# Which operand of the expert gate-and-up product is held and which streams, in a macaron block on one core

## The chip, the cores and the metric

The kernel runs on 1 core of one Trainium2 chip. The metric is the device time of one execution in microseconds (us), median of several runs. Inputs, weights and all arithmetic are fp32.

## The reference

A block of three sublayers over 4096 tokens of 256 numbers: half a feed-forward layer with routed experts, attention (local in segments of 64 tokens, and global over the segments' means), and half the same feed-forward layer again. Each sublayer reads the layer-normed input and adds its answer. What the change touches is the expert part, here cut from the reference:

```python
logits = xf @ gate_weight.T                      # 32 experts
...
_, topk_idx = jax.lax.top_k(masked, TOP_K)       # 6 experts for each token
...
combine = jnp.zeros((T, E)).at[jnp.arange(T)[:, None], topk_idx].add(tw)

def expert_step(acc, inp):
    gu, dn, c = inp
    g = xf @ gu[:I].T                            # I = 128
    u = xf @ gu[I:].T
    o = jax.nn.silu(g) * u @ dn.T
    return (acc + c[:, None] * o, None)
...
x = x + 0.5 * ffn(layernorm(x))
x = x + attention(layernorm(x))
x = x + 0.5 * ffn(layernorm(x))
```

## The kernel before

The program runs each feed-forward layer in three parts. The first routes the tokens: each token's row, with its routing weights and the places its answers go to, is written by GpSimd's indirect DMAs to the DRAM table dispatch_rows, once for each of its 6 experts, so that rows of one expert lie together. The second is the expert stage. The third sums the six answers of a token. Routing of the second layer runs beside the attention.

The expert stage works through NB = 224 blocks of 128 rows. A small table in SBUF (itab) names for each block its expert and its first row in the DRAM table. All experts' weights stay in SBUF: wgu (gate and up, two halves c of the contraction of 256, 256 columns for each expert) and wdn (down, 256 columns for each expert). Expert numbers are only known at run time, so an engine that picks weights reads the number from itab into a register, and its instruction's address is worked out from it.

Block n goes through these steps; the loop of each engine is written out by hand, four blocks to an iteration, as a function step(n, q), and semaphores tie the engines together:

- SyncE loads 128 rows to blk (line 485).
- TensorE transposes the rows' two halves into PSUM (tx, line 782). ScalarE copies them to xbt (xt_copy, line 1218): x with its 256 numbers on the partitions.
- ScalarE copies the expert's gate and up weights from wgu to the buffer staged (stage, line 1226; the trace shows the buffer as ans, in whose memory it lies). Its register load is at line 1237.
- TensorE makes gate and up (line 791 and the lines behind it; the trace shows all products with the helper's line 669). The held operand (the first after the output in mm) is the staged weights, 128 x 128, and what streams is xbt, 128 columns: two halves of the output times two halves of the contraction are four products. The result has the hidden number on the partitions and the tokens in the columns.
- ScalarE takes the silu of the gate half to sg (line 1232). VectorE multiplies it with the up half to hb (line 1665).
- TensorE makes the down product (line 803): hb is held, and the expert's 256 columns of wdn stream. The expert's number comes from a register loaded at line 808. Tokens are on the partitions again.
- VectorE multiplies the rows with their routing weights to yb (line 1674). The weight and the destination of each row were picked by two operations with the block's expert (pick, line 1654), and didx holds the destination (line 1671).
- GpSimd writes the rows by an indirect DMA to the table answers (line 630).

In one step TensorE does, in this order, gate and up of block n, down of block n - 2, and the transposes of block n + 2. ScalarE does the silu of block n, then the copies of block n + 2 (x and weights). VectorE does the product of block n, the weighting of block n - 2, and the picks of block n + 2. PSUM holds 2 banks for the transposes, 4 for gate and up (GU + q), and 2 for down.

The operand order is that of this helper, and the held operand is its second argument:

```python
def mm(out_, lhs, rhs, start=True, stop=True):
    return nc.tensor.matmul(out_, lhs, rhs, start=start, stop=stop)
```

In rows of the trace a product reads as ps<-streaming,held: ps<-xbt,ans is gate and up, ps<-wdn,hb is down, and ps<-ident,blk is a transpose, where the identity streams and the rows are held.

Of the kernel before, what the change touches and what calls it, by code (L numbers as in the profile page):

```python
# [10 lines left out]
ALU = mybir.AluOpType  # L11
# [98 lines left out]
def build(nc, x_in, gate_t, gate_bias, wgu_in, wdn_in, wsg_in, wsu_in, wsd_in,  # L110
          wi_l, bi_l, wo_l, bo_l, wi_g, bi_g, wo_g, bo_g, out):
    ctx = ExitStack()
    with ctx:
# [3 lines left out]
        def sem(name):  # L117
# [80 lines left out]
        xbt = sb("xbt", [P, 2, D])  # L198
        sg = sb("sg", [P, 2, I])
        hb = sb("hb", [P, 2, I])  # L200
        yb = sb("yb", [P, 4, D])
        picked = sb("picked", [P, 2, E])
        wcol = sb("wcol", [P, 4])
# [29 lines left out]
        staged = flat[:, E * E + 4 * P:E * E + 4 * P + 2 * KC * 2 * I].rearrange(  # L233
            "p (j c i) -> p j c i", j=2, c=KC)
        at = [0]

        def share(*shape):
# [90 lines left out]
        class ExpertSems:  # L328
            def __init__(self, n):
                self.n = n  # L330
                s = lambda name: sem(f"{name}_{n}")
                self.cnt = s("tb_diag")
                self.bc = s("tb_bc")
                self.tab = s("tb_tab")
                self.ld = [s(f"ex_ld{q}") for q in range(4)]
                self.tx = s("ex_tx")
                self.xt = s("ex_xt")
                self.pick = s("ex_pick")
                self.staged = s("ex_staged")
                self.gu = s("ex_gu")  # L340
                self.sg = s("ex_sg")
                self.h = s("ex_h")
                self.d = s("ex_d")
# [426 lines left out]
        TX, GU, DN = 0, 2, 6  # L770

        def pe_experts(pe, s):

            expert = [pe.alloc_register(f"expert{j}_{s.n}") for j in range(2)]
            pe.wait_ge(s.tab, 1)
            pe.wait_ge(ld_exp, 16 * 3 * (NT // 2))

            def tx(n, q):

                pe.wait_ge(s.ld[q], 16 * (n // 4 + 1) if isinstance(n, int) else n * 4 + (16 - 4 * q))  # L780
                for c in range(KC):
                    m = pe.transpose(ps[:, TX + q % 2, c * P:(c + 1) * P], blk[:, q, c * P:(c + 1) * P], ident[:])  # L782
                m.then_inc(s.tx, 1)

            def step(n, q, m=None):
                j = q % 2
                if m is None or n < NB:
                    pe.wait_ge(s.staged, n + 1)  # L790
                    pe.wait_ge(s.xt, n + 1)

                    for half in range(2):
                        for c in range(KC):
                            g = mm(ps[:, GU + q, half * P:(half + 1) * P],
                                   staged[:, j, c, half * I:(half + 1) * I],
                                   xbt[:, j, c * P:(c + 1) * P], start=(c == 0), stop=(c == KC - 1))
                    g.then_inc(s.gu, 1)
                if m is None or n >= 2:
                    e = pe.snap(expert[j], min_val=0, max_val=E - 1)  # L800
                    pe.wait_ge(s.h, n - 1)
                    positive(pe, s.y, n - 3)
                    mm(ps[:, DN + j, 0:D], hb[:, j, :], wdn[:, bass.ds(e * D, D)]).then_inc(s.d, 1)
                if m is None or n + 2 < NB:
# [409 lines left out]
        def act_experts(act, s):  # L1214
            def xt_copy(n, j):
                act.wait_ge(s.tx, n + 1)
                positive(act, s.gu, n - 1)
                act.copy(xbt[:, j, :], ps[:, TX + j, 0:D]).then_inc(s.xt, 1)  # L1218

            expert = [act.alloc_register(f"staged_expert{j}_{s.n}") for j in range(2)]  # L1220
# [7 lines left out]
            def step(n, q, m=None):  # L1228
                j = q % 2
                act.wait_ge(s.gu, n + 1)  # L1230
                positive(act, s.h, n - 1)
                act.activation(sg[:, j, :], ps[:, GU + q, 0:P], ACT.Silu).then_inc(s.sg, 1)  # L1232
                if m is None or n + 2 < NB:
                    xt_copy(n + 2, j)
                    stage(n + 2, j)
                if m is None or n + 3 < NB:
                    act.reg_load(expert[1 - j], itab[0:1, bass.ds(n + 3, 1)])

            act.wait_ge(s.tab, 1)
            act.wait_ge(ld_exp, 16 * 3 * (NT // 2))  # L1240
            for j in range(2):
                act.reg_load(expert[j], itab[0:1, j:j + 1])
            xt_copy(0, 0)
            stage(0, 0)
            xt_copy(1, 1)
            stage(1, 1)
            act.reg_load(expert[0], itab[0:1, 2:3])
            for n in range(4):
                step(n, n, m=0)
            with act.Fori(1, NB // 4 - 1) as g:  # L1250
                for q in range(4):
                    step(g * 4 + q, q)
            for n in range(NB - 4, NB):
                step(n, n % 4, m=0)

        def act_combine(act, s):
            def body(i, j):
# [385 lines left out]
        def v_experts(v, st, s):  # L1643
# [3 lines left out]
            def pick(n, q):  # L1647

                v.wait_ge(s.ld[q], 16 * (n // 4 + 1) if isinstance(n, int) else n * 4 + (16 - 4 * q))

                positive(v, s.pick, n * 2)
                positive(v, s.y, n - 3)
# [428 lines left out]
```

## Time and profile before

| what | value |
|---|---|
| median of 3 runs | 1514.9 us (1507.53 to 1518.98) |
| profiled execution, its own time | 1517.9 us |
| its span in the trace | 1515.9 us |
| TensorE busy | 1317.7 us (87%) |
| VectorE busy | 1098.0 us (72%) |
| ScalarE busy | 796.0 us (53%) |
| GpSimd busy | 926.3 us (61%) |
| mean granted TensorE clock | 0.901 |

PE is TensorE's products, PEld its weight loads, DVE is VectorE, ACT ScalarE, POOL GpSimd, SP SyncE. The span is what the trace covers; the execution's own time has some 2 us around it. Busy time is the sum of an engine's records. Those of TensorE overlap, and the ends of its products are modelled, so its pace is read from starts and not from durations. An fp32 product appears as two records with a weight load each, a transpose as one. The granted clock is a share of 2.4 GHz: 1.00 is the 2.4 GHz level, 0.50 is 1.2 GHz.

### The profile page before, as it was taken

To read this page: it belongs to the slowest core of one execution; us is meant where nothing else is said; L and a number is where in the kernel's file an instruction comes from. 1 tells how busy PE (TensorE), PEld (TensorE's weight loads), DVE (VectorE), ACT (ScalarE), POOL (GpSimd) and SP (SyncE) were. 2 spreads that over 40 slices of the span, in tenths; PEclk is the share of its full clock that TensorE was granted. 3 is DMA by queue.
4 is the path that set the end of the run, shared out by engine and by line. 5 is a ranking of instruction groups with operands and counts; after the bars stand their busy time and mean duration, and the time that the engine had idled before them with its cause. 6 is when DMAs were issued, how large, how long until landed. Compare 5 with 4: busy or idle time off the path is not lost. (4 is left out here: it accounts for less than half of the span.)

```text
span 1515.9 us, 52087 instructions
## 1 busy us (share of the span) xinstructions
PE 1317.7 (87%) x11024; PEld 1160.6 (77%) x11025; DVE 1098.0 (72%) x5500; ACT 796.0 (53%) x2312; POOL 926.3 (61%) x981
## 2 busy tenths in 40 slices
PE   6877762799999999789989999952999999999896
PEld 5766651799999999678766767742999999999895
DVE  6776554588887888577478888873777777777686
ACT  3433330577777777300466666721777777777110
POOL 3777777466666666432027676775666666666687
PEclk8777775899999999899799999955999999999998
DMA  9963333465565555496013333433565556554799
GB/s 314 404 257 128 128 130 126 152 185 187 183 187 180 184 185 172 140 323 234 2 47 134 132 129 126 147 142 120 176 189 186 184 179 187 179 185 139 249 313 325
DMA packets 156144, 275.48 MB, mean 182 GB/s; under 512 B 29094, under 2 KB 108475, under 8 KB 156096
## 3 DMA queue, kind: packets, MB, share of 16 engines
q1 hardware_dynamic: 112000, 157.39, 33.6%
q0 software_dynamic: 39936, 113.33, 20.3%
q10 hardware_dynamic: 4160, 4.19, 0.8%
q8 instruction: 21, 0.34, 0.1%
q14 instruction: 27, 0.22, 0.0%
HBM read 147.90 MB, written 135.27 MB: 187 GB/s over the span
## 5 line engine op out<-in xcount | busy, mean ns | idle before, releaser
L630 POOL DMA_INDIRECT answers<-yb,didx x448 | 440.6, 983 | 281.4 <-issue 198.2
L669 PE MATMUL ps<-xbt,ans 128*128 128x128 f32 x3584 | 476.4, 276 | 0.2
L669 PEld LDWEIGHTS ps<-xbt,ans 128*128 128x128 f32 x3584 | 438.1, 193 | 1.6 <-issue 0.8
L1218 ACT COPY xbt<-ps 128x256 f32<-128x256 f32 x448 | 166.9, 372 | 220.7 <-PE ps L782 219.1
L614 POOL DMA_INDIRECT dispatch_rows<-blk,idx x192 | 190.9, 995 | 144.9 <-issue 129.7
L1654 DVE SCALAR_TENSOR_TENSOR picked<-iota_e,etab,blk 128x32 f32<-128x32 f32 x896 | 190.5, 250 | 121.8 <-DVE yb L1674 79.7
L1226 ACT COPY ans<-wgu 128x512 f32 x448 | 278.5, 622 | 0.0
L669 PE MATMUL ps<-wdn,hb 128*128 x896 | 267.8, 381 | 1.4 <-DVE yb L1674 1.3
L590 POOL DMA_INDIRECT dispatch_rows<-blk,idx x192 | 187.5, 976 | 76.9 <-issue 75.0
L1674 DVE TENSOR_SCALAR yb<-ps,wcol 128x256 f32<-128x256 f32 x448 | 216.2, 483 | 0.5 <-PE ps L669 0.5
L782 PE MATMUL ps<-ident,blk 128*128 128x128 f32 x896 | 172.7, 275 | 37.1 <-DMA blk<-dispatch_rows 36.7
L782 PEld LDWEIGHTS ps<-ident,blk 128*128 128x128 f32 x896 | 126.7, 142 | 82.5 <-issue 36.9
L1665 DVE TENSOR_TENSOR hb<-ps,sg 128x128 f32<-128x128 f32 x448 | 130.2, 291 | 52.5 <-ACT sg L1232 22.9
L669 PEld LDWEIGHTS ps<-wdn,hb 128*128 128x128 f32 x896 | 136.0, 192 | 2.9 <-issue 2.9
L1232 ACT ACTIVATE sg<-ps 128x128 f32<-128x128 f32 x448 | 124.4, 278 | 20.8 <-PE ps L669 13.0
L669 PE MATMUL ps<-wsd,hsh 128*128 128x256 f32 x256 | 91.6, 508 | 5.2 <-DVE hsh L1783 4.4
L1334 ACT ACTIVATE ans<-ps,nmax 128x64 f32<-128x64 f32 x256 | 76.4, 322 | 29.1 <-DVE nmax L1883 28.9
L1671 DVE TENSOR_TENSOR didx<-dcol,ans 128x1 int32<-128x1 f32 x448 | 73.3, 164 | 4.8 <-DMA answers<-yb,didx 2.7
L669 PEld LDWEIGHTS ps<-wsd,hsh 128*128 128x128 f32 x256 | 62.1, 260 | 18.5 <-DVE hsh L1783 4.8
L1654 DVE DVE_READ_ACCUMULATOR picked<-iota_e,etab,blk 128x1 f32 x896 | 74.3, 83 | 0.0
L669 PEld LDWEIGHTS ps<-xnt,wsgu 128*128 128x128 f32 x512 | 65.8, 207 | 1.9
L669 PEld LDWEIGHTS ps<-blk,wsgu 128*128 128x128 f32 x512 | 63.4, 196 | 4.6 <-DMA blk<-normed_transposed 3.1
(216 smaller groups left out, 1891.8 us busy)
## 6 DMA issues: line engine op xcount, KB each, us to landing
blk<-dispatch_rows SPq DMA_DIRECT2D x448, 160.0 KB
ans<-answers SPq DMA_DIRECT2D x54, 512.0 KB, 4.4
ans<-answers SPq DMA_DIRECT2D x54, 256.0 KB, 4.3
wgu<-in_gate_up SPq DMA_DIRECT2D x32, 256.0 KB
answers<-yb,didx POOLq DMA_INDIRECT x448
dispatch_rows<-blk,idx POOLq DMA_INDIRECT x384
dispatch_rows<-padt SPq DMA_DIRECT2D x32, 160.0 KB
yb<-answers SPq DMA_DIRECT2D x10, 512.0 KB, 5.2
```

Of the source, the lines that this page charges most:

```text
L590: pool.indirect_dma_start(out=rows_dram, out_offset=bass.IndirectOffsetOnAxis(ap=idx[:, q, k:k + 1], axis=0), in_=rows[:, q, :], in_offset ...
L614: pool.indirect_dma_start(out=rows_dram, out_offset=bass.IndirectOffsetOnAxis(ap=idx[:, q, k:k + 1], axis=0), in_=rows[:, q, :], in_offset ...
L630: pool.indirect_dma_start(out=answers_dram, out_offset=bass.IndirectOffsetOnAxis(ap=didx[:, q:q + 1], axis=0), in_=yb[:, q, :], in_offset= ...
L669: return nc.tensor.matmul(out_, lhs, rhs, start=start, stop=stop)
L782: m = pe.transpose(ps[:, TX + q % 2, c * P:(c + 1) * P], blk[:, q, c * P:(c + 1) * P], ident[:])
L1218: act.copy(xbt[:, j, :], ps[:, TX + j, 0:D]).then_inc(s.xt, 1)
L1226: act.copy(staged[:, j, :, :], wgu[:, :, bass.ds(e * (2 * I), 2 * I)]).then_inc(s.staged, 1)
L1232: act.activation(sg[:, j, :], ps[:, GU + q, 0:P], ACT.Silu).then_inc(s.sg, 1)
L1334: a = act.activation(ssub[:, at_, :], ps[:, r, c * SEG:(c + 1) * SEG], ACT.Exp, bias=nmax[:, h:h + 1], scale=float(HDL) ** -0.5, accum_out ...
L1654: v.scalar_tensor_tensor(out=picked[:, k, :], in0=iota_e[:], scalar=etab[:, bass.ds(n, 1)], in1=blk[:, q, col:col + E], op0=ALU.is_equal, ...
L1665: v.tensor_tensor(hb[:, j, :], ps[:, GU + q, P:2 * P], sg[:, j, :], ALU.mult).then_inc(s.h, 1)
L1674: v.tensor_scalar(yb[:, k, :], ps[:, DN + j, 0:D], wcol[:, k:k + 1], None, ALU.mult).then_inc(s.y, 1)
```

## The change

Gate and up swap their operands. The block's x (xbt) is held and the expert's 256 columns of wgu stream, straight from the resident weights: two products of 256 columns (one for each half of the contraction) into columns 0 to 255 of one bank. The tokens are then on the partitions. The copy of the weights, its buffer and its semaphore are gone, and so is ScalarE's register load.

The hidden tile has to be turned for the down product: TensorE transposes hb into one of two PSUM banks (HT, line 816 of the kernel after), and ScalarE copies it to the new tile hbt, which the down product then holds. With the tokens on the partitions, VectorE multiplies with the routing weight in the same operation as with the up half, and the last operation becomes a plain copy to yb. Gate and up now have 2 banks, since 2 of the 4 go to the turned tile. TensorE keeps two register pairs, now and old: the expert's number is loaded once for gate and up, a block ahead, and moved on for the down product.

The order in a step is now, on TensorE: gate and up of n, down of n - 2, turning of n - 1, transposes of n + 2; on ScalarE: silu of n, copy of the turned tile of n - 1, copy of x of n + 2.

```diff
-                    pe.wait_ge(s.staged, n + 1)
                     pe.wait_ge(s.xt, n + 1)
-                    for half in range(2):
-                        for c in range(KC):
-                            g = mm(ps[:, GU + q, half * P:(half + 1) * P],
-                                   staged[:, j, c, half * I:(half + 1) * I],
-                                   xbt[:, j, c * P:(c + 1) * P], start=(c == 0), stop=(c == KC - 1))
+                    for c in range(KC):
+                        g = mm(ps[:, GU + j, 0:2 * I], xbt[:, j, c * P:(c + 1) * P],
+                               wgu[:, c, bass.ds(e * (2 * I), 2 * I)], start=(c == 0), stop=(c == KC - 1))
                     g.then_inc(s.gu, 1)
+                if m is None or n + 1 < NB:
+                    pe.reg_mov(old[1 - j], now[1 - j])
+                    pe.reg_load(now[1 - j], itab[0:1, bass.ds(n + 1, 1)])
...
                 if m is None or n >= 2:
-                    e = pe.snap(expert[j], min_val=0, max_val=E - 1)
-                    pe.wait_ge(s.h, n - 1)
+                    e2 = pe.snap(old[j], min_val=0, max_val=E - 1)
+                    pe.wait_ge(s.hts, n - 1)
                     positive(pe, s.y, n - 3)
-                    mm(ps[:, DN + j, 0:D], hb[:, j, :], wdn[:, bass.ds(e * D, D)]).then_inc(s.d, 1)
+                    mm(ps[:, DN + j, 0:D], hbt[:, j, :], wdn[:, bass.ds(e2 * D, D)]).then_inc(s.d, 1)
+                if m is None or 1 <= n < NB + 1:
+                    pe.wait_ge(s.h, n)
+                    pe.transpose(ps[:, HT + 1 - j, 0:P], hb[:, 1 - j, :], ident[:]).then_inc(s.ht, 1)
...
-                if m is None or 1 <= n < NB + 1:
-                    pe.reg_load(expert[1 - j], itab[0:1, bass.ds(n - 1, 1)])
...
-            def stage(n, j):
-                e = act.snap(expert[j], min_val=0, max_val=E - 1)
-                positive(act, s.gu, n - 1)
-                act.copy(staged[:, j, :, :], wgu[:, :, bass.ds(e * (2 * I), 2 * I)]).then_inc(s.staged, 1)
...
+                if m is None or n >= 1:
+                    act.wait_ge(s.ht, n)
+                    positive(act, s.d, n - 2)
+                    act.copy(hbt[:, 1 - j, :], ps[:, HT + 1 - j, 0:P]).then_inc(s.hts, 1)
                 if m is None or n + 2 < NB:
                     xt_copy(n + 2, j)
-                    stage(n + 2, j)
...
-                    positive(v, s.d, n - 1)
-                    v.tensor_tensor(hb[:, j, :], ps[:, GU + q, P:2 * P], sg[:, j, :], ALU.mult).then_inc(s.h, 1)
+                    positive(v, s.ht, n - 1)
+                    v.wait_ge(s.pick, n * 2 + 2)
+                    v.scalar_tensor_tensor(out=hb[:, j, :], in0=ps[:, GU + j, I:2 * I],
+                                           scalar=wcol[:, q:q + 1], in1=sg[:, j, :],
+                                           op0=ALU.mult, op1=ALU.mult).then_inc(s.h, 1)
...
-                    v.wait_ge(s.pick, n * 2 - 2)
-                    v.tensor_scalar(yb[:, k, :], ps[:, DN + j, 0:D], wcol[:, k:k + 1], None, ALU.mult).then_inc(s.y, 1)
+                    v.tensor_copy(yb[:, k, :], ps[:, DN + j, 0:D]).then_inc(s.y, 1)
```

TensorE in the expert loop before, one block (the third of four in an iteration); ISA and TENSOR_LOAD are work of its sequencer on registers:

```order
L669 MATMUL ps<-xbt,ans 128x128 [waits ex_xt_0,ex_staged_0]
L669 MATMUL ps<-xbt,ans 128x128 x3
L669 ISA [waits ex_y_0,ex_h_0]
L669 MATMUL ps<-wdn,hb 128x256
L780 ISA
L782 MATMUL ps<-ident,blk 128x128 [waits ex_ld0_0]
L782 MATMUL ps<-ident,blk 128x128
L808 ISA
L808 TENSOR_LOAD itab
```

The same block in the loop after:

```order
L669 ISA [waits ex_xt_0]
L669 MATMUL ps<-wgu,xbt 128x256
L669 ISA
L669 MATMUL ps<-wgu,xbt 128x256
L803 ISA
L804 TENSOR_LOAD itab
L669 ISA [waits ex_y_0,ex_hts_0]
L669 MATMUL ps<-wdn,hbt 128x256
L816 MATMUL ps<-ident,hb 128x128 [waits ex_h_0]
L785 ISA
L787 MATMUL ps<-ident,blk 128x128 [waits ex_ld0_0]
L787 MATMUL ps<-ident,blk 128x128
```

Four products became two, a transpose of hb was added behind the down product, and the register load moved from the end of the block to the place before the down product, which now waits for the turned copy (ex_hts).

ScalarE in the same loop, one block, before:

```order
L1232 ACTIVATE sg<-ps 128x128 [waits ex_h_0,ex_gu_0]
L1216 REGISTER_ALU
L1218 COPY xbt<-ps 128x256 [waits ex_gu_0,ex_tx_0]
L1226 ISA [waits ex_gu_0]
L1226 COPY ans<-wgu 128x512
L1237 ISA
L1237 TENSOR_LOAD itab
```

And after:

```order
L1235 ACTIVATE sg<-ps 128x128 [waits ex_h_0,ex_gu_0]
L1239 COPY hbt<-ps 128x128 [waits ex_d_0,ex_ht_0]
L1227 REGISTER_ALU
L1229 COPY xbt<-ps 128x256 [waits ex_gu_0,ex_tx_0]
```

The copy of the weights and the register load are gone, and the copy of the turned tile stands between the silu and the copy of x.

## Rows read from the trace of the kernel before

**Rows 1.** The page: busy time by engine; TensorE's granted clock in 40 slices.

```profile
PE 1317.7 (87%) x11024; PEld 1160.6 (77%) x11025; DVE 1098.0 (72%) x5500; ACT 796.0 (53%) x2312; POOL 926.3 (61%) x981
...
PEclk8777775899999999899799999955999999999998
```

**Rows 2.** Busy time in the two expert stages, first line is the columns.

```profile
core 0: us, PE busy (x) PEld busy (x) DVE busy (x) ACT busy (x) POOL busy (x), PEclk, DMA share, GB/s
...
275.00:622.00 347.00, 346.86 (x2681) 323.84 (x2679) 279.29 (x1554) 260.04 (x669) 216.38 (x220) 1.00 0.57 177
...
1055.00:1405.00 350.00, 349.15 (x2689) 325.80 (x2690) 274.18 (x1564) 262.48 (x673) 217.54 (x222) 0.99 0.58 178
```

**Rows 3.** Timeline of TensorE, two blocks: start, duration, engine, line, operation, tiles, count.

```profile
440.28 1.06 PE L669 MATMUL ps<-xbt,ans 128*128 128x128 f32 x8
441.17 0.60 PE L669 MATMUL ps<-wdn,hb 128*128 x2
441.61 0.38 PE L782 MATMUL ps<-ident,blk 128*128 128x128 f32 x2
441.82 1.06 PE L669 MATMUL ps<-xbt,ans 128*128 128x128 f32 x8
442.72 0.60 PE L669 MATMUL ps<-wdn,hb 128*128 x2
443.15 0.38 PE L782 MATMUL ps<-ident,blk 128*128 128x128 f32 x2
```

**Rows 4.** Timeline of TensorE: gate and up of two blocks, seven blocks apart.

```profile
281.06 1.06 PE L669 MATMUL ps<-xbt,ans 128*128 128x128 f32 x8
...
291.88 0.39 PE L669 MATMUL ps<-xbt,ans 128*128 128x128 f32 x2
```

**Rows 5.** Timeline, TensorE's weight loads behind the down product's start.

```profile
441.39 0.36 PEld L782 LDWEIGHTS ps<-ident,blk 128*128 128x128 f32 x2
...
442.61 0.30 PEld L669 LDWEIGHTS ps<-wdn,hb 128*128 128x128 f32 x2
```

**Rows 6.** Timeline, ScalarE in the same block.

```profile
440.48 0.37 ACT L1218 COPY xbt<-ps 128x256 f32<-128x256 f32 x1 [0.38 <-PE ps L782]
...
440.75 0.62 ACT L1226 COPY ans<-wgu 128x512 f32 x1
...
441.37 0.28 ACT L1232 ACTIVATE sg<-ps 128x128 f32<-128x128 f32 x1
```

**Rows 7.** Timeline, VectorE in the same block.

```profile
440.33 0.29 DVE L1665 TENSOR_TENSOR hb<-ps,sg 128x128 f32<-128x128 f32 x1
...
440.79 0.48 DVE L1674 TENSOR_SCALAR yb<-ps,wcol 128x256 f32<-128x256 f32 x1
...
441.47 0.25 DVE L1654 SCALAR_TENSOR_TENSOR picked<-iota_e,etab,blk 128x32 f32<-128x32 f32 x1 [0.20 <-DVE yb L1674]
...
441.88 0.29 DVE L1665 TENSOR_TENSOR hb<-ps,sg 128x128 f32<-128x128 f32 x1
```

**Rows 8.** Line 808, TensorE's register load: duration ns min/median/max, first and last start.

```profile
L808 PEldq TENSOR_LOAD <-itab x448: 296/312/618, 275.8 to 1402.8; - x150
```

**Rows 9.** Groups by line: busy us, mean ns of one, idle before them.

```profile
L782 PE MATMUL ps<-ident,blk 128*128 128x128 f32 x896 | 172.7, 275 | 37.1 <-DMA blk<-dispatch_rows 36.7 <-ACT xbt L1218 0.5
...
L1783 DVE TENSOR_TENSOR hsh<-ssg,ps 128x256 f32<-128x256 f32 x32 | 13.2, 414 | 5.6 <-ACT ssg L1260 5.4
...
L1789 DVE SCALAR_TENSOR_TENSOR xres<-ps,xres 128x256 f32 x24 | 10.1, 419 | 10.8 <-POOL xres L651 10.8
```

**Rows 10.** Timeline, TensorE's weight loads of the last three down products.

```profile
1402.30 0.30 PEld L669 LDWEIGHTS ps<-wdn,hb 128*128 128x128 f32 x2
1402.78 0.30 PEld L669 LDWEIGHTS ps<-wdn,hb 128*128 128x128 f32 x2 [0.18 <-issue]
1404.13 0.30 PEld L669 LDWEIGHTS ps<-wdn,hb 128*128 128x128 f32 x2 [1.05 <-issue]
```

**Rows 11.** Timeline, the first weight load of gate and up in the second stage.

```profile
1055.61 1.78 PEld L669 LDWEIGHTS ps<-xbt,ans 128*128 128x128 f32 x8 [0.24 <-ACT ans L1226]
```

More of the change, by code:

```diff
@@ L200, in build @@
         hb = sb("hb", [P, 2, I])
+        hbt = sb("hbt", [P, 2, I])
         yb = sb("yb", [P, 4, D])
@@ L338, in __init__ @@
                 self.pick = s("ex_pick")
-                self.staged = s("ex_staged")
                 self.gu = s("ex_gu")
@@ L342, in __init__ @@
                 self.h = s("ex_h")
+                self.ht = s("ex_ht")
+                self.hts = s("ex_hts")
                 self.d = s("ex_d")
@@ L768, in pe_table @@
             m.then_inc(s.bc, 1)
-        TX, GU, DN = 0, 2, 6
+        TX, GU, HT, DN = 0, 2, 4, 6
         def pe_experts(pe, s):
-            expert = [pe.alloc_register(f"expert{j}_{s.n}") for j in range(2)]
+            now = [pe.alloc_register(f"expert_now{j}_{s.n}") for j in range(2)]
+            old = [pe.alloc_register(f"expert_old{j}_{s.n}") for j in range(2)]
             pe.wait_ge(s.tab, 1)
             pe.wait_ge(ld_exp, 16 * 3 * (NT // 2))
+            pe.reg_load(now[0], itab[0:1, 0:1])
+            pe.reg_mov(now[1], 0)
+            pe.reg_mov(old[0], 0)
+            pe.reg_mov(old[1], 0)
             def tx(n, q):
@@ L789, in step @@
                 if m is None or n < NB:
-                    pe.wait_ge(s.staged, n + 1)
+                    e = pe.snap(now[j], min_val=0, max_val=E - 1)
                     pe.wait_ge(s.xt, n + 1)
-                    for half in range(2):
-                        for c in range(KC):
-                            g = mm(ps[:, GU + q, half * P:(half + 1) * P],
-                                   staged[:, j, c, half * I:(half + 1) * I],
-                                   xbt[:, j, c * P:(c + 1) * P], start=(c == 0), stop=(c == KC - 1))
-                    g.then_inc(s.gu, 1)
+                    for c in range(KC):
+                        g = mm(ps[:, GU + j, 0:2 * I], xbt[:, j, c * P:(c + 1) * P],
+                               wgu[:, c, bass.ds(e * (2 * I), 2 * I)], start=(c == 0), stop=(c == KC - 1))
+                    g.then_inc(s.gu, 1)
+                if m is None or n + 1 < NB:
+                    pe.reg_mov(old[1 - j], now[1 - j])
+                    pe.reg_load(now[1 - j], itab[0:1, bass.ds(n + 1, 1)])
+                elif n + 1 == NB:
+                    pe.reg_mov(old[1 - j], now[1 - j])
                 if m is None or n >= 2:
-                    e = pe.snap(expert[j], min_val=0, max_val=E - 1)
-                    pe.wait_ge(s.h, n - 1)
+                    e2 = pe.snap(old[j], min_val=0, max_val=E - 1)
+                    pe.wait_ge(s.hts, n - 1)
                     positive(pe, s.y, n - 3)
-                    mm(ps[:, DN + j, 0:D], hb[:, j, :], wdn[:, bass.ds(e * D, D)]).then_inc(s.d, 1)
+                    mm(ps[:, DN + j, 0:D], hbt[:, j, :], wdn[:, bass.ds(e2 * D, D)]).then_inc(s.d, 1)
+                if m is None or 1 <= n < NB + 1:
+                    pe.wait_ge(s.h, n)
+                    pe.transpose(ps[:, HT + 1 - j, 0:P], hb[:, 1 - j, :], ident[:]).then_inc(s.ht, 1)
                 if m is None or n + 2 < NB:
                     tx(n + 2, (q + 2) % 4)
-                if m is None or 1 <= n < NB + 1:
-                    pe.reg_load(expert[1 - j], itab[0:1, bass.ds(n - 1, 1)])
             tx(0, 0)
@@ L1218, in xt_copy, with step @@
                 act.copy(xbt[:, j, :], ps[:, TX + j, 0:D]).then_inc(s.xt, 1)
-            expert = [act.alloc_register(f"staged_expert{j}_{s.n}") for j in range(2)]
-            def stage(n, j):
-                e = act.snap(expert[j], min_val=0, max_val=E - 1)
-                positive(act, s.gu, n - 1)
-                act.copy(staged[:, j, :, :], wgu[:, :, bass.ds(e * (2 * I), 2 * I)]).then_inc(s.staged, 1)
[L1228 to L1232, printed above, removed]
+            def step(n, j, m=None):
+                if m is None or n < NB:
+                    act.wait_ge(s.gu, n + 1)
+                    positive(act, s.h, n - 1)
+                    act.activation(sg[:, j, :], ps[:, GU + j, 0:I], ACT.Silu).then_inc(s.sg, 1)
+                if m is None or n >= 1:
+                    act.wait_ge(s.ht, n)
+                    positive(act, s.d, n - 2)
+                    act.copy(hbt[:, 1 - j, :], ps[:, HT + 1 - j, 0:P]).then_inc(s.hts, 1)
                 if m is None or n + 2 < NB:
                     xt_copy(n + 2, j)
-                    stage(n + 2, j)
[L1236 to L1242, printed above, removed]
             xt_copy(0, 0)
-            stage(0, 0)
             xt_copy(1, 1)
[L1246 to L1254, printed above, removed]
+            step(0, 0, m=0)
+            step(1, 1, m=0)
+            step(2, 0, m=0)
+            step(3, 1, m=0)
+            with act.Fori(2, NB // 2 - 1) as pair:
+                step(pair * 2, 0)
+                step(pair * 2 + 1, 1)
+            for n in range(NB - 2, NB + 1):
+                step(n, n % 2, m=0)
         def act_combine(act, s):
@@ L1651, in pick @@
                 positive(v, s.pick, n * 2)
-                positive(v, s.y, n - 3)
+                positive(v, s.h, n - 3)
                 for k, (col, out_) in enumerate(((COL_W, wcol), (COL_DEST, dcol))):
```

2 lines of the change are left out of this document (removed).

## The prediction

> **What bounds the kernel now.** I read the page's table by engine first, then the stretches by stage, then the timeline of the expert loop, and last the single lines of that loop. The page says that TensorE is busy for 87% of the span, and the row of its clock shows 9 (90% or more) through two long stretches [rows 1]. Those are the two expert stages, 275 to 622 us and 1055 to 1405 us. The table of stretches gives TensorE 346.86 of 347 us and 349.15 of 350 us there, at a granted clock of 1.00 and 0.99 (the 2.4 GHz level), against some 79% for VectorE and 75% for ScalarE [rows 2]. A busy TensorE alone proves little, since its records overlap. The proof is the beat: the starts of the gate-and-up products at 281.06 and 291.88 us are 7 blocks apart [rows 4], so one block takes 10.82 / 7 = 1.546 us. 448 blocks (224 in each pass) make 692.6 us of the 1515.9.
>
> The reader should split that beat into what the array spends on each kind of work. Records of fp32 products come two to a product of 128x128 or 128x256, records of transposes one to each. From start to start [rows 3]: 8 records of 128 columns take 0.89 us (0.111 each); 2 of 256 columns (the down product) take 0.44 and 0.43 us (0.2175 each); the 2 transposes take 0.21 and 0.22 us (0.108 each). 0.893 + 0.435 + 0.218 = 1.546: nothing is left over. The array never waits, and its time follows the columns that stream through it (128 or 256) and not the number of products. The other engines keep its beat: ScalarE's silu starts 0.20 us after the products' slot has ended (441.17 to 441.37) [rows 3, 6], and VectorE's round from one product with the up half to the next is 1.55 us (440.33 to 441.88) [rows 7].
>
> **The change part by part, for one block.**
>
> *Gate and up with x stationary.* Removed are 4 products of 128 columns, 8 records, 0.893 us. Added are 2 products of 256 columns (the contraction is still in two halves), 4 records. The down product is the same form with the same dynamic address, so 4 x 0.2175 = 0.870 us. Gain 0.023 us. The streamed columns are 512 before and 512 after; only the small cost of a record goes.
>
> *The hidden tile is turned back.* With tokens on the partitions, the hidden tile must be transposed for the down product. That is one more transpose on TensorE, priced from the pair in the loop: 0.22 / 2 = 0.108 us. It is not hidden by anything, since the array has no gap. Loss 0.108 us.
>
> TensorE's new beat is 0.870 + 0.435 + 0.108 + 0.218 = 1.631 us, 0.085 us more than now.
>
> *ScalarE.* It loses the copy of weights, 0.62 us, and gains a copy of 128 columns out of PSUM. The trace has no such copy; by the nearest rows it lies between the silu of the same shape, 0.28 us, and the copy of twice the width, 0.37 us [rows 6]. I take 0.28. Its block falls from 1.27 us to 0.93 us. That gives nothing back: it was under the beat already, and idle before the copy of x (0.38 us) [rows 6].
>
> *VectorE.* The product with the up half takes the routing weight along as a third factor, and the last operation becomes a plain copy. Between a two-operand and a three-operand operation of 256 columns the trace shows 414 and 419 ns [rows 9], so I take no difference for the first; for the second, 0.48 us is the upper bound [rows 7] and a gain of some 0.1 us the lower. The round can thus be 1.45 to 1.56 us, inside 1.631. It gives nothing: the engine waits a little more. With both of the new costs at their worst (0.05 us for the third factor) it is 1.60, still inside.
>
> *The longer chain.* After T, the end of a block's gate-and-up slot, the steps are now: silu from T + 0.20 to T + 0.48; VectorE's product done by T + 1.00 (441.17 to 442.17) [rows 3, 7]; its transpose in TensorE's order only at T + 0.435 + 0.108 + 0.218 + 0.870 + 0.435 = T + 2.07. Here 1.07 us are spare. The transpose ends its slot at T + 2.17, the copy runs from T + 2.37 to T + 2.65 (ScalarE has done the next silu at T + 2.11), and is seen 0.20 us later, at T + 2.85. The down product comes two beats after T, at T + 3.26. 0.4 us are spare. Behind that wait stand, in TensorE's row, the turning of the hidden tile, the two transposes of x and the next gate and up; so if the 0.4 us did not suffice, the whole beat would grow by the lack. The gate and up now has two PSUM banks instead of four. The writer of a bank comes two blocks later, behind a transpose that has waited for the reader, so no wait is added.
>
> *TensorE's register loads.* The load of the expert's number stood behind the transposes and was needed after the next gate and up, 0.89 us of array work later. Now it stands behind the gate and up, and is needed for the next one, with 0.435 + 0.108 + 0.218 = 0.76 us of array work between. A load takes 296 to 618 ns, median 312 [rows 8]. So it is covered. If the cover were gone, it would cost up to 0.31 us a block. That the sequencer can take a load and an address calculation between two down products is seen in the tail: the weight loads at 1402.30 and 1402.78 are 0.48 us apart where 0.435 is the array's own pace [rows 10]. Every gate-and-up product now has an address calculation of its own, two more a block, against six fewer queue entries (24 to 18), and the entries last longer.
>
> *The edges.* At the start the first product waited for the copied weights (the weight load at 1055.61 is released by that copy) [rows 11]; without it some 0.3 to 0.5 us are won. At the end the last block's chain has a transpose and a copy more: 0.11 + 0.20 + 0.28 + 0.20 = 0.8 us, partly beside a wait of 1.05 us that is there now [rows 10]. Twice a few tenths each way: I take 0, with bounds of -1 and +1.5 us.
>
> **Sum.** 448 x (-0.023 + 0.108) = +38.1 us. The profiled execution took 1517.9 us (span 1515.9), so the sum is 1556.0; that execution lies 3 us (0.2%) over the median of 1514.9, and for the median I forecast 1553 us, 2.5% slower.
>
> Two rules of the Trainium skill speak to this. The first row to see is that a transpose's record lasts 275 ns on average [rows 9] while its slot is 0.108 us [rows 3], because the next record starts before it ends. The Trainium skill (TensorE: Matmul & The Clock Gate, Part 4: PE-mode transpose) gives some 275 ns for a transpose in a kernel's context. By that price the sum would be 448 x (0.275 - 0.023) = +113 us, and the third rival below is that case; with the durations of the trace, start to start, it is +38 us. The other row is TensorE's weight loads, busy 323.84 of 347 us (93%) [rows 2]. The Trainium skill (Perfetto Trace Analysis, Identifying the Most-Contended Engine) takes that share, and not the products' own, as the measure of nearness to the limit. The change takes 3 of 12 loads out of a block, so by this it should gain; what that comes to is the first rival.
>
> **The rivals.**
>
> *Weight loads set the pace: not slower.* If each of 12 loads held the array for 1.546 / 12 = 0.129 us, 9 would take 1.16 us, and the bound would pass to VectorE's round, 1.53 to 1.55 us. The kernel would end at 1515 - 448 x 0.016 = 1508 us to 1515 us. It decides wherever a load costs more than the columns behind it. For it: the 93%. Against it: behind 2 loads of the down product pass 0.435 us, behind 2 of transposes 0.22 us [rows 3, 5]; equal loads, twice the time.
>
> *The sequencer runs dry.* The load or the wait for the copied hidden tile comes late, and the array idles in each block. Price 0 to 0.31 us a block, 448 x 0.31 = 139 us at most: 1553 to 1692 us. For it: the wait now stands ahead of all else that TensorE does in the block, and the spare time is only 0.4 us. Against it: the sequencer has not cost one gap in either stage [rows 2].
>
> *The turned tile isn't overlapped.* The transpose costs its record, 275 ns, as it waits on data made elsewhere: 0.167 us more a block, 1553 + 75 = 1628 us. Against it: the data is there 1 us before.
>
> **How the numbers follow.** Forecast 0.83, no gain or loss by the first rival 0.05, the sequencer 0.08, the transpose 0.04. The forecast's own bounds are 0.070 to 0.100 us a block and the edges: 1545 to 1562 us, and runs of this kernel spread by some 6 us. The range reaches into the sequencer's case: 1542 to 1590 us. About 1% is what a measurement tells from no change, 15 us; the forecast is well outside it. Faster 0.02, within 1% 0.05, slower 0.93.
>
> **What would show it.** TensorE still busy at 99% in two stages at clock 1.00, each longer by some 19 us (366 and 369); a beat of 1.63 us; 4 records of gate and up in 0.87 us; the new transpose's slot at 0.11 us; ScalarE down from 796 us to about 640 us without effect; the rest of the program unchanged. A beat of 1.55 or less would make it wrong, as would idle time of TensorE before the down product (the wait for the copied hidden tile) or a clock under 1.00 in these stages.

## The result and the profile after

The kernel after takes 1548.1 us (median of 9 runs, 1544.02 to 1551.10) against 1512.2 us (9 runs, 1505.83 to 1518.98) for the kernel before. The ratio is 1.0232, with a 95% interval of 1.0206 to 1.0259: slower, by some 35 us.

The page of after, busy time by engine, and then the table of stretches in the two expert stages (first line the columns):

```profile
PE 1342.4 (87%) x9680; PEld 1141.6 (74%) x9681; DVE 1075.0 (70%) x5500; ACT 649.6 (42%) x2311; POOL 924.0 (60%) x981
```

```profile
core 0: us, PE busy (x) PEld busy (x) DVE busy (x) ACT busy (x) POOL busy (x), PEclk, DMA share, GB/s
275.00:638.00 363.00, 363.00 (x2005) 317.22 (x2003) 262.51 (x1553) 187.54 (x668) 216.18 (x220) 1.00 0.55 169
...
1073.00:1436.00 363.00, 362.11 (x2015) 317.01 (x2014) 266.66 (x1542) 185.61 (x662) 218.55 (x223) 1.00 0.55 168
```

Against [rows 1, 2] the reader is to see four things. ScalarE has lost 146 us of work and the kernel is slower. TensorE has over 1300 records fewer and is still busy for 363.00 and 362.11 of 363 us. Its weight loads are down from 93% to 87% of the stage. The clock stands at 1.00 in both stages, where it was 1.00 and 0.99. The busy time alone does not show that the array has no gap: in experiment 5 it reads 299.94 of 300 us although the array waits in each block. The proof is in the pieces below.

The timeline of TensorE in after shows one block piece by piece (start, duration, engine, line, operation, tiles, count), and then two starts of gate and up, seven blocks apart:

```profile
450.76 0.59 PE L669 MATMUL ps<-wdn,hbt 128*128 x2
...
451.19 0.27 PE L816 MATMUL ps<-ident,hb 128*128 128x128 f32 x1
...
451.30 0.38 PE L787 MATMUL ps<-ident,blk 128*128 128x128 f32 x2
...
451.51 1.03 PE L669 MATMUL ps<-wgu,xbt 128*128 x4
...
452.38 0.59 PE L669 MATMUL ps<-wdn,hbt 128*128 x2
```

```profile
280.89 1.03 PE L669 MATMUL ps<-wgu,xbt 128*128 x4
...
292.26 1.03 PE L669 MATMUL ps<-wgu,xbt 128*128 x4
```

The beat, the time from one block to the next, is 11.37 / 7 = 1.624 us, where it was 1.546 [rows 4]. Its pieces, start to start: down 0.43, the turned tile 0.11, the two transposes 0.21, gate and up 0.87 us for 0.89 [rows 3]. They add up to 1.62, so nothing is left for a wait. 448 x (1.624 - 1.546) = 35 us, the whole of the measured difference. The profiled spans differ by less, 30.0 us (1545.9 against 1515.9); what is outside the expert stages is the same code and took some 5 us less in this execution (the table behind experiment 8 has both parts).

ScalarE and VectorE in the same block:

```profile
451.04 0.28 ACT L1235 ACTIVATE sg<-ps 128x128 f32<-128x128 f32 x1 [0.57 <-PE ps L669]
...
451.55 0.35 DVE L1665 SCALAR_TENSOR_TENSOR hb<-ps,wcol,sg 128x128 f32<-128x128 f32 x1 [0.56 <-PE ps L816]
451.57 0.27 ACT L1239 COPY hbt<-ps 128x128 f32<-128x128 f32 x1 [0.26 <-PE ps L816]
451.73 0.38 ACT L1229 COPY xbt<-ps 128x256 f32<-128x256 f32 x1
...
451.88 0.42 DVE L1675 COPY yb<-ps 128x256 f32<-128x256 f32 x1
...
452.17 0.41 PEld L669 LDWEIGHTS ps<-wdn,hbt 128*128 128x128 f32 x2
```

Both engines wait more than before [rows 6, 7]; VectorE idled 0.56 us ahead of its product. (The row puts that wait down to the turning at line 816. The operation waits for several semaphores, and the silu, which ended at 451.32, is the last that it needs: VectorE starts 0.23 us after it.) The copy of the turned tile ends at 451.84, and the weight load that needs it starts at 452.17, so this wait costs nothing here.

### The profile page after: what moved, and what is told of

Read it like the earlier page. It is cut to its first block and busy times, and to the rows that moved or that the text cites. A ratio compares the mean times of both kernels' runs of the same rounds, so it can differ in the third digit from the quotient of the medians.

```text
span 1545.9 us, 49304 instructions
## 1 busy us (share of the span) xinstructions
PE 1342.4 (87%) x9680; PEld 1141.6 (74%) x9681; DVE 1075.0 (70%) x5500; ACT 649.6 (42%) x2311; POOL 924.0 (60%) x981
## 5 line engine op out<-in xcount | busy, mean ns | idle before, releaser
L669 PE MATMUL ps<-wgu,xbt 128*128 x1792 | 464.2, 382 | 0.0
L669 PEld LDWEIGHTS ps<-wgu,xbt 128*128 128x128 f32 x1792 | 308.3, 192 | 23.2
L1665 DVE SCALAR_TENSOR_TENSOR hb<-ps,wcol,sg 128x128 f32<-128x128 f32 x448 | 157.2, 351 | 167.3 <-ACT sg L1235 99.0
L669 PE MATMUL ps<-wdn,hbt 128*128 x896 | 267.3, 380 | 1.8 <-ACT hbt L1239 1.8
L669 PEld LDWEIGHTS ps<-wdn,hbt 128*128 128x128 f32 x896 | 169.8, 190 | 26.3 <-issue 3.5
L1675 DVE COPY yb<-ps 128x256 f32<-128x256 f32 x448 | 187.0, 417 | 2.5 <-PE ps L669 2.5
L1239 ACT COPY hbt<-ps 128x128 f32<-128x128 f32 x448 | 118.8, 265 | 118.0 <-PE ps L816 118.0
L787 PEld LDWEIGHTS ps<-ident,blk 128*128 128x128 f32 x896 | 112.5, 142 | 72.1 <-DMA blk<-dispatch_rows 38.6
L816 PE MATMUL ps<-ident,hb 128*128 128x128 f32 x448 | 122.2, 273 | 0.0
L816 PEld LDWEIGHTS ps<-ident,hb 128*128 128x128 f32 x448 | 63.4, 141 | 11.5
```

The lines of the kernel that those rows point to most:

```text
L816: pe.transpose(ps[:, HT + 1 - j, 0:P], hb[:, 1 - j, :], ident[:]).then_inc(s.ht, 1)
L1239: act.copy(hbt[:, 1 - j, :], ps[:, HT + 1 - j, 0:P]).then_inc(s.hts, 1)
L1665: v.scalar_tensor_tensor(out=hb[:, j, :], in0=ps[:, GU + j, I:2 * I], scalar=wcol[:, q:q + 1], in1=sg[:, j, :], op0=ALU.mult, op1=ALU.mult ...
L1675: v.tensor_copy(yb[:, k, :], ps[:, DN + j, 0:D]).then_inc(s.y, 1)
```

## The experiments

Each is compared with the kernel before on the same chip; where it is compared with after, I subtract the two ratios (a hundredth is 15 us). The main theory: the array has no gap, so a block costs the sum of its records' slots (a slot is the time from one record's start to the next one's): 0.11 us for a record of 128 columns and 0.216 us for one of 256; the loss is the added transpose, 0.108 us, less 0.029 us for the four records saved. The rivals: weight loads set the pace; the longer chain or the sequencer makes the array wait; the streamed weights or VectorE's new operations cost.

**1. The swap alone, on the kernel before.** The turning is left out; the down product holds the unturned tile.

```diff
-                    for half in range(2):
-                        for c in range(KC):
-                            g = mm(ps[:, GU + q, half * P:(half + 1) * P],
-                                   staged[:, j, c, half * I:(half + 1) * I],
-                                   xbt[:, j, c * P:(c + 1) * P], start=(c == 0), stop=(c == KC - 1))
+                    for c in range(KC):
+                        g = mm(ps[:, GU + q, 0:2 * I], xbt[:, j, c * P:(c + 1) * P],
+                               staged[:, j, c, :], start=(c == 0), stop=(c == KC - 1))
```

> The kernel before with only the operands of gate and up swapped: x is held, 256 columns of the copied weights stream, two products for four. The turning of the hidden tile is left out, so the down product holds an unturned tile (its answer is another, its time the same). Theory (streamed columns plus a small cost of each record): beat 1.546 - 0.029 = 1.517 us, 448 x 0.029 = 13 us less, 1499 against 1512. Rival (weight loads pace the array): 8 loads for 12, the bound passes to VectorE's round, also some 1.53 us; it expects TensorE no longer at 99% busy. Rival (the swap itself costs, for instance by the streamed weights): slower than before by up to 35 us.

Measured: 1502.2 us, ratio 0.9924 (0.9896 to 0.9951), 11.5 us less; 13 were expected. The timeline of TensorE:

```profile
450.92 1.03 PE L669 MATMUL ps<-ans,xbt 128*128 128x256 f32 x4
451.79 0.59 PE L669 MATMUL ps<-wdn,hb 128*128 x2
452.22 0.38 PE L782 MATMUL ps<-ident,blk 128*128 128x128 f32 x2
452.44 1.03 PE L669 MATMUL ps<-ans,xbt 128*128 128x256 f32 x4
```

And two of its gate-and-up starts, seven blocks apart:

```profile
279.63 1.03 PE L669 MATMUL ps<-ans,xbt 128*128 128x256 f32 x4
...
290.24 1.03 PE L669 MATMUL ps<-ans,xbt 128*128 128x256 f32 x4
```

The beat is 10.61 / 7 = 1.516 us, and its pieces (0.87, 0.43 and 0.22 us) leave nothing for a wait. So the swap is itself a small gain, and with 8 loads for 12 the array is still the bound. A load that held the array for 0.129 us would have given 8 x 0.129 = 1.03 us, and the array would have idled; instead two loads go with 0.43 us in the down product and two with 0.22 us in the transposes. TensorE's busy time, 299.89 of 300 us between 300 and 600 us, was named as a sign ahead of the run, but it is a weak one, since a wait need not show in it (experiment 5).

**2. The transpose alone, on the kernel before.** Its result is read by nobody.

```diff
                     positive(pe, s.y, n - 3)
+                    pe.transpose(ps[:, TX + j, D:D + P], hb[:, j, :], ident[:])
                     mm(ps[:, DN + j, 0:D], hb[:, j, :], wdn[:, bass.ds(e * D, D)]).then_inc(s.d, 1)
```

> The kernel before with one transpose of the hidden tile added in each block ahead of the down product; nobody reads its result and nobody waits for it. Theory: the array has no gap, so the beat becomes 1.546 + 0.108 = 1.654 us, +48 us, 1560. Rival (only the longer chain through transpose and copy costs, not the array's time): no change, 1512. Rival (a transpose costs its whole record of 0.275 us): +123 us.

Measured: ratio 1.0362 (1.0325 to 1.0399), +55 us by the ratio, 1567.1 us. The expected 48 us lie just under the interval (+49 to +60 us). The timeline of TensorE:

```profile
450.06 1.06 PE L669 MATMUL ps<-xbt,ans 128*128 128x128 f32 x8
450.96 0.27 PE L803 MATMUL ps<-ident,hb 128*128 128x128 f32 x1
451.07 0.60 PE L669 MATMUL ps<-wdn,hb 128*128 x2
451.50 0.38 PE L782 MATMUL ps<-ident,blk 128*128 128x128 f32 x2
451.72 1.06 PE L669 MATMUL ps<-xbt,ans 128*128 128x128 f32 x8
```

The transpose takes 0.11 us (450.96 to 451.07) and the beat is 1.66 us (450.06 to 451.72). 448 x 0.11 = 49 us, so the trace agrees with the theory and the timed runs lie some 6 us higher. The two expert stages of the profiled execution (1559.4 us) are 47 us longer than before (table below), as the theory says; where the timed runs, all slower than this one, have their 6 us is open. Both rivals are out: the cost is there with no chain behind the transpose, and it is far from 123 us.

**3. The kernel after without the turning.** The down product holds hb and waits for it, gate and up have four banks, and the copy to hbt is gone. Not shown in the cut: ScalarE's loop is written for four blocks an iteration again, and VectorE waits for the down product where it waited for the turning.

```diff
-                        g = mm(ps[:, GU + j, 0:2 * I], xbt[:, j, c * P:(c + 1) * P],
+                        g = mm(ps[:, GU + q, 0:2 * I], xbt[:, j, c * P:(c + 1) * P],
...
-                    pe.wait_ge(s.hts, n - 1)
+                    pe.wait_ge(s.h, n - 1)
...
-                    mm(ps[:, DN + j, 0:D], hbt[:, j, :], wdn[:, bass.ds(e2 * D, D)]).then_inc(s.d, 1)
-                if m is None or 1 <= n < NB + 1:
-                    pe.wait_ge(s.h, n)
-                    pe.transpose(ps[:, HT + 1 - j, 0:P], hb[:, 1 - j, :], ident[:]).then_inc(s.ht, 1)
+                    mm(ps[:, DN + j, 0:D], hb[:, j, :], wdn[:, bass.ds(e2 * D, D)]).then_inc(s.d, 1)
```

> The kernel after with the transpose of the hidden tile and its copy left out (the down product holds the unturned tile; four PSUM banks for gate and up as before). Weights still stream from their resident place, with TensorE's two register pairs. Theory: beat 1.625 - 0.108 = 1.517 us, 49 us less than after: 1499, the same as e1 within 3 us, since ScalarE's copy and the register loads cost nothing on either side. Rival (address calculations and register loads in TensorE's sequencer cost part of the slowdown): slower than e1 by over 5 us. Rival (VectorE becomes the bound): its round of 1.45 us lies under 1.517, so no.

Measured: 1498.4 us, ratio 0.9897 (0.9865 to 0.9929); 1499 was expected. The timeline of TensorE:

```profile
450.73 1.03 PE L669 MATMUL ps<-wgu,xbt 128*128 x4
451.60 0.59 PE L669 MATMUL ps<-wdn,hb 128*128 x2
452.03 0.38 PE L787 MATMUL ps<-ident,blk 128*128 128x128 f32 x2
452.25 1.03 PE L669 MATMUL ps<-wgu,xbt 128*128 x4
```

The beat is that of experiment 1, 1.52 us, though here ScalarE copies no weights and TensorE does three address calculations a block where it did one. The intervals of 1 and 3 overlap, and in the traces the two expert stages differ by 0.9 us (table below). So neither the copy of weights nor TensorE's registers nor VectorE's new operations have a price that shows (6 and 7 take two of them alone), and from after to this kernel 0.0335 x 1512 = 51 us go, where 49 were expected: the turning is more than the whole loss.

**4. The swap with the streamed weights cut in two.** As 1, with four products of 128 columns.

```diff
-                    for c in range(KC):
-                        g = mm(ps[:, GU + q, 0:2 * I], xbt[:, j, c * P:(c + 1) * P],
-                               staged[:, j, c, :], start=(c == 0), stop=(c == KC - 1))
+                    for half in range(2):
+                        for c in range(KC):
+                            g = mm(ps[:, GU + q, half * P:(half + 1) * P],
+                                   xbt[:, j, c * P:(c + 1) * P],
+                                   staged[:, j, c, half * I:(half + 1) * I], start=(c == 0), stop=(c == KC - 1))
```

> e1 with the streamed weights cut in two again: four products of 128 columns, x held, 8 records and 8 loads for gate and up as in the kernel before. Theory: the beat is that of before, 1.546 us, 1512 us, so the 0.029 us that e1 wins are the cost of 4 records (0.007 us each) and not of which operand is held. Rival (which operand streams matters): as fast as e1 or slower than before by over 5 us.

Measured: ratio 1.0026 (1.0006 to 1.0046), 4 us over before, where none were expected. The timeline of TensorE:

```profile
451.27 1.06 PE L669 MATMUL ps<-ans,xbt 128*128 128x128 f32 x8
452.17 0.60 PE L669 MATMUL ps<-wdn,hb 128*128 x2
...
452.82 0.94 PE L669 MATMUL ps<-ans,xbt 128*128 128x128 f32 x7
```

The beat is 1.55 us again (451.27 to 452.82), with x held as in 1. The two expert stages take as long as before to 0.1 us (table below), so the trace doesn't show the 4 us of the timed runs in the loop. The gain of 1 is the cost of four records, 0.007 us each, and not of the operand that is held. A record has one load with it, so whether those 0.007 us belong to the record or to its load, these runs can't tell.

**5. The kernel after with ScalarE's two copies exchanged.** No work is added.

```diff
-                if m is None or n >= 1:
-                    act.wait_ge(s.ht, n)
-                    positive(act, s.d, n - 2)
-                    act.copy(hbt[:, 1 - j, :], ps[:, HT + 1 - j, 0:P]).then_inc(s.hts, 1)
                 if m is None or n + 2 < NB:
                     xt_copy(n + 2, j)
+                if m is None or n >= 1:
+                    act.wait_ge(s.ht, n)
+                    positive(act, s.d, n - 2)
+                    act.copy(hbt[:, 1 - j, :], ps[:, HT + 1 - j, 0:P]).then_inc(s.hts, 1)
```

> The kernel after with ScalarE's two copies in the other order: x first, then the turned tile. All work is the same. The down product's weight load comes 0.98 us after the slot of the turning in the trace of after (451.19 to 452.17); the copy is seen at some 452.04 now. Theory (the chain has only 0.1 to 0.4 us to spare): the copy ends 0.48 us later, TensorE idles some 0.3 to 0.4 us in each block before the down product, beat about 1.95 to 2.0 us, +145 to +170 us on after. Rival (the chain is far from the bound, or the loads run ahead anyway): under +10 us.

Measured: 1618.8 us, ratio 1.0659 (1.0621 to 1.0697), some 65 us over after. The mechanism is there, the size is less than half of what was expected. The timeline of ScalarE and TensorE, two blocks:

```profile
441.53 0.37 ACT L1229 COPY xbt<-ps 128x256 f32<-128x256 f32 x1 [0.62 <-PE ps L787]
441.80 0.27 ACT L1241 COPY hbt<-ps 128x128 f32<-128x128 f32 x1
442.33 0.30 PEld L669 LDWEIGHTS ps<-wdn,hbt 128*128 128x128 f32 x2 [0.37 <-issue]
442.33 0.69 PE L669 MATMUL ps<-wdn,hbt 128*128 x2
...
445.40 0.27 ACT L1241 COPY hbt<-ps 128x128 f32<-128x128 f32 x1
445.80 0.30 PEld L669 LDWEIGHTS ps<-wdn,hbt 128*128 128x128 f32 x2 [0.25 <-issue]
445.81 0.69 PE L669 MATMUL ps<-wdn,hbt 128*128 x2
447.65 0.69 PE L669 MATMUL ps<-wdn,hbt 128*128 x2
...
449.48 0.69 PE L669 MATMUL ps<-wdn,hbt 128*128 x2
451.22 0.69 PE L669 MATMUL ps<-wdn,hbt 128*128 x2
```

And its table of stretches, 300 to 600 us:

```profile
300.00:600.00 300.00, 299.94 (x1510) 224.54 (x1509) 198.35 (x1174) 137.23 (x504) 164.67 (x168) 1.00 0.52 160
```

The down products start 1.84, 1.83 and 1.74 us apart (445.81, 447.65, 449.48, 451.22). The wait is seen as idle time of the weight load; TensorE's own row still says busy for 299.94 of 300 us, with 1510 records where after has 1664. So a busy share of 100% does not show that the array has no gap. The spacing of the starts shows it. Two things made it cheaper than I had reckoned. The two copies start 0.27 us apart though the first has a record of 0.37 us. And a load that comes late may have its product right behind it (442.33 both), where it ran 0.21 us ahead in after (452.17 and 452.38). The two kinds of beat belong to two kinds of block: the copy ends at 442.07 and the load starts 0.26 us later (0.23 us in the blocks of 447.65 and 449.48), in others at 445.67 and 0.13 us later. In the first two blocks of an iteration an address calculation stands between the wait and the load (in the order of after: REGISTER_ALU with the wait for ex_hts, then ISA, then the product), in the other two the wait is on the address calculation itself. That this instruction makes the 0.13 us is read from the order and wasn't tried alone.

**6. The kernel after with VectorE as before.** Two-operand product, weight in the last operation; the picks wait for that operation again (not in the cut).

```diff
-                    v.scalar_tensor_tensor(out=hb[:, j, :], in0=ps[:, GU + j, I:2 * I],
-                                           scalar=wcol[:, q:q + 1], in1=sg[:, j, :],
-                                           op0=ALU.mult, op1=ALU.mult).then_inc(s.h, 1)
+                    v.tensor_tensor(hb[:, j, :], ps[:, GU + j, I:2 * I], sg[:, j, :], ALU.mult).then_inc(s.h, 1)
...
-                    v.tensor_copy(yb[:, k, :], ps[:, DN + j, 0:D]).then_inc(s.y, 1)
+                    v.wait_ge(s.pick, n * 2 - 2)
+                    v.tensor_scalar(yb[:, k, :], ps[:, DN + j, 0:D], wcol[:, k:k + 1], None, ALU.mult).then_inc(s.y, 1)
```

> The kernel after with VectorE's operations as before: a two-operand product with the up half (0.29 us for 0.35) and the routing weight in the last operation (0.48 us for 0.42). Theory: VectorE is not the bound in either form, the same time as after within 5 us (1548). Rival (VectorE's form decides the chain to the turning): a change of over 10 us.

Measured: ratio 1.0230 (1.0192 to 1.0268), that of after. VectorE is no part of the loss.

**7. The kernel after with a copy of weights given back to ScalarE.** Nobody reads it. It takes the weights from a fixed place, so ScalarE's register load does not come back.

```diff
                     xt_copy(n + 2, j)
+                    act.copy(staged[:, j, :, :], wgu[:, :, 0:2 * I])
```

> The kernel after with ScalarE's copy of 128x512 weights put back behind the copy of x; nobody reads it. ScalarE's block becomes 0.93 + 0.62 = 1.55 us of a beat of 1.625. Theory: ScalarE's idle time of 0.57 us before the silu takes nearly all of it; the silu comes 0.05 to 0.1 us later, inside the slack; no change within 8 us. Rival (the chain is already at its limit): each 0.1 us of delay appears in the beat, +20 to +45 us.

Measured: ratio 1.0197 (1.0154 to 1.0239), not above after. Its table of stretches, 300 to 600 us:

```profile
300.00:600.00 300.00, 300.00 (x1664) 261.81 (x1663) 218.65 (x1293) 246.60 (x740) 181.25 (x185) 1.00 0.57 177
```

ScalarE is busy for 246.60 of 300 us where after has 155.65, and TensorE keeps its 1664 records in 300 us, the same number as after. What the change took from ScalarE was worth nothing.

**8. The kernel after with the copy of the turned tile made twice.** The first goes to a place that nobody reads (shown as ans in its trace).

```diff
+                    act.copy(spare, ps[:, HT + 1 - j, 0:P])
                     act.copy(hbt[:, 1 - j, :], ps[:, HT + 1 - j, 0:P]).then_inc(s.hts, 1)
```

> The kernel after with ScalarE's copy of the turned tile made twice, the first to a place that nobody reads, so that the second ends some 0.17 to 0.27 us later. In the trace of after the copy ends 0.33 to 0.40 us before the down product's weight load; e5 shows that 0.13 us suffice in two blocks of four and 0.26 us in the other two, and that a product stands up to 0.10 us closer to its weight load when that comes late. Theory (spare 0.14 us where the wait is dear and 0.2 us where it is cheap, and 0.1 us more by the load's lead): nothing or little, 0 to 0.05 us a block, 1549 to 1570. Rival (each delay of this copy appears in the beat in full): +75 to +120 us. Rival (the lead of the load gives nothing): about +0.07 us a block, 1580.

Measured: 1550.2 us, ratio 1.0242 (1.0209 to 1.0274), that of after. Its timeline:

```profile
450.74 0.27 ACT L1240 COPY ans<-ps 128x128 f32<-128x128 f32 x1 [0.26 <-PE ps L817]
450.90 0.27 ACT L1241 COPY hbt<-ps 128x128 f32<-128x128 f32 x1
...
451.46 0.36 PEld L670 LDWEIGHTS ps<-wdn,hbt 128*128 128x128 f32 x2
451.63 0.59 PE L670 MATMUL ps<-wdn,hbt 128*128 x2
```

The tile is ready 0.16 us later (450.74 to 450.90), the load's lead shrinks from 0.21 to 0.17 us, and the array does not wait. With 5 this brackets the spare time of the chain: a delay of 0.16 us is free. In 5 the copy ended 1.07 us after the turning's start (451.75 to 452.82 in its trace), in after 0.65 us (451.19 to 451.84; 0.58 in every second block): that is 0.42 to 0.49 us more, and costs 0.12 to 0.21 us a block.

**The expert stages by themselves.** From the start of the first down product's record to that of the last, both stages added, in the profiled executions (first and last start in the view of the tile wdn); the rest is the span less this:

| kernel | two stages, us | against | rest, us |
|---|---|---|---|
| before | 688.4 | | 827.5 |
| after | 723.4 | +35.0 on before | 822.5 |
| 1, swap only | 675.3 | -13.1 on before | 824.9 |
| 2, transpose only | 735.4 | +47.0 on before | 822.3 |
| 3, no turning | 674.4 | -49.0 on after | 819.1 |
| 4, halves | 688.4 | 0.0 on before | 825.7 |
| 5, copies exchanged | 795.4 | +72.0 on after | 825.8 |
| 6, VectorE as before | 723.8 | +0.4 on after | 823.6 |
| 7, copy given back | 723.3 | -0.1 on after | 829.7 |
| 8, copy twice | 724.4 | +1.0 on after | 819.0 |

In the stages the theory of slots holds to about 1 us (13, 48, 49, 0, 0 and 0 were expected of 1, 2, 3, 4, 6 and 7). The rest varies by 11 us between these executions and does not follow the edits, so a timed ratio that is off its forecast by 4 to 7 us says nothing against the theory. The cost of experiment 5 is 72 us in its stages, 0.16 us a block, where the ratios gave 65.

No version that computes the reference beat the kernel before: the faster two, 1 and 3, leave the turning out.

## Why the prediction was right, and where it missed

- *The bound.* TensorE's array without a gap, at the same clock. It held: the four pieces add up to the beat, and the beat carries the whole difference. The busy time that was named as the sign of it, 99%, is a weak one, since experiment 5 has it too.
- *The transpose, +0.108 us.* It held (0.11 us in after and in experiment 2), and experiments 2 and 3 isolate it from both sides.
- *Gate and up, -0.023 us.* It was -0.030 in the beat of experiment 1 (1.546 to 1.516). The price of a 256-column record, 0.2175 us, came from two readings of 0.43 and 0.44 us; four of them take 0.865 us, 0.216 each. This is the 3 us between the forecast of +38 and the +35 measured.
- *ScalarE's copy worth nothing.* Shown by experiments 3 and 7.
- *VectorE.* This step missed. I took no price for the third factor, and 0.05 us as its worst; the operation takes 0.35 us for 0.29 [rows 7], 0.06 more. I had compared operations of 256 columns that both read a row from SBUF, and whose factor was a constant; here the factor is a column of another tile. That this is the reason was not tried alone. I also took the round of 1.53 to 1.55 us for VectorE's own limit; it is TensorE's beat, which VectorE follows, and in experiment 1 the same operations keep 1.516. The copy takes 0.42 us and not 0.48, so the round is no longer than before, and experiment 6 shows that neither mattered.
- *The chain, 0.4 us to spare.* That the chain costs nothing held, but the 0.4 us were too many. I counted to the down product's start; what waits for the copy is its weight load, 0.21 us ahead (452.17 and 452.38). From the copy's end to that load are 0.33 us (451.84 to 452.17), of which experiment 5 shows 0.13 to 0.26 to be needed: 0.07 to 0.20 are spare before the load is late. The runs give a first cost of the array's time between 0.16 and 0.42 us of delay. The price that I gave for having too little, the lack in full, was too high: experiment 5 expected 145 to 170 us and measured 65.
- *The register loads and address calculations.* Covered, as forecast (experiment 3).
- *The edges, 0.* Nothing here tests them: an effect of 1 us is lost in what the rest of the program varies by (table above).
- *The rivals.* Weight loads as the pace: the Trainium skill (Perfetto Trace Analysis, Identifying the Most-Contended Engine) takes their busy share, beside the share of the peak arithmetic that is reached, for the nearness to the limit. The share fell from 93% to 87% and the stage became longer; here the slots of the streamed columns decide. The transpose at its record: the Trainium skill (TensorE: Matmul & The Clock Gate, Part 4: PE-mode transpose) gives some 275 ns in a kernel's context; the record lasts 273 ns here and the slot 0.11 us, and experiment 2 shows that the time follows the slot. The sequencer running dry: the pieces of after leave nothing for a wait, and experiment 5 shows what a wait before the down product looks like.

## What to carry to other kernels

Whether the array has a gap is read from its records' starts, piece by piece, and not from its busy share. Where it has none, price an edit by the columns that stream through it, read from start to start, and not by the count of products, the length of a record or the weight loads. Swapping the held and the streamed operand leaves the columns as they are and turns the result around; if the next product needs it the old way, the turning is paid in full, and work taken off an engine with idle time does not pay it back. Before a new hop between engines goes in, subtract: when its result is there against when the next weight load wants it, and who stands behind that load.

## What was not expected of the hardware

- TensorE's busy time reads 299.94 of 300 us while each block is 0.12 to 0.21 us longer than in after, by a weight load that comes late (experiment 5).
- A VectorE product of 128 columns out of PSUM takes 0.35 us with a factor by partition from another tile and 0.29 us without; a row of 256 columns out of PSUM takes 0.42 us as a plain copy and 0.48 us with such a factor.
- ScalarE starts its next copy before the record of the last has ended: 0.27 us after a copy with a record of 0.37 us (experiment 5), 0.16 us after one of 0.27 us (experiment 8).
- A weight load that waits can be followed by its product at once (442.33 us in experiment 5), where it otherwise leads by 0.21 us; its product's first record then lasts longer, and the pair takes 0.53 us to the next start (451.22 to 451.75 in that trace) for 0.43.
- A wait that ends at the address calculation reaches the load in 0.13 us, one that ends an instruction earlier in 0.23 to 0.26 us (experiment 5, by the order of the instructions).
